# A four-layer graph network: the bias of layer 2's edge product moves from TensorE to VectorE

**Trace summary.** How to read it: one execution, slowest core, us unless ns; L and a number is a source line. 1 busy time by engine, 2 the same in 40 slices (tenths; PEclk the granted TensorE clock), 3 DMA queues, 4 the chain that set the end, 5 groups by cost and what they waited for, 6 DMA issues and landing times.

```text
span 5078.2 us, 115847 instructions
## 1 busy us (share of the span) xinstructions
PE 4459.0 (88%) x30257; PEld 2852.5 (56%) x30257; DVE 2712.5 (53%) x7659; ACT 2158.7 (43%) x4605; POOL 3208.0 (63%) x3346
## 2 busy tenths in 40 slices
PE   2898999997999989989999999999987888888883
PEld 1344444443444444447777777777766666666662
DVE  5233333332222222225666666666657888888886
ACT  2354545443444444436666666666651111111110
POOL 0777777775777777766555555555537766666661
PEclk6788888887888888879999999999988888888886
DMA  5454445544555555554444444444435555555552
GB/s 193 131 145 142 143 143 143 144 143 121 164 165 164 165 165 164 164 147 136 122 121 124 124 121 125 122 122 124 123 95 151 149 149 154 146 150 152 149 150 76
DMA packets 470943, 715.29 MB, mean 141 GB/s; under 512 B 154099, under 2 KB 363636, under 8 KB 470772
## 3 DMA queue, kind: packets, MB, share of 16 engines
q0 software_dynamic: 159936, 436.95, 30.4%
q1 hardware_dynamic: 185300, 142.92, 10.0%
q10 hardware_dynamic: 125664, 134.92, 8.3%
HBM read 598.82 MB, written 115.61 MB: 141 GB/s over the span
## 4 chain that ended last, share of the span: by engine, by line
PE 53%; issue 13%; POOL 9%; DVE 9%; DMA 9%; DVEq 2%; ACT 1%; SPq 1%; ACTq 0%; POOLq 0%
POOL rows L505 9%; PE ps_fold L596 6%; PE ps_sum L575 6%; PE ps_edge L620 5%; DMA rows<-table,idx 5%; PE ps_edge L630 4%; PE ps_edge L773 4%; PE ps_edge L647 3%; PE ps_edge L646 3%; PE ps_edge L642 3%; PE ps_edge L645 3%; DMA arena<-in_rbf 3%; PE ps_node L521 2%; PE ps_sum L584 2%; PE ps_node L522 2%
## 5 line engine op out<-in xcount | busy, mean ns | idle before, releaser
L505 POOL DMA_INDIRECT rows<-table,idx x3332 | 3205.7, 962 | 1685.4 <-issue 1016.3
L1345 ACT COPY parts<-ps_sum 96x256 f32<-96x256 f32 (+1 forms) x1176 | 427.3, 363 | 1820.9 <-PE ps_sum L584 969.5
L596 PEld LDWEIGHTS ps_fold<-stacked,parts 96*128 96x128 f32 (+1 forms) x4704 | 675.0, 206 | 467.3 <-issue 374.5
L596 PE MATMUL ps_fold<-stacked,parts 96*128 96x32 f32 (+1 forms) x4704 | 757.1, 286 | 145.3 <-DVE acc L978 120.8
L978 DVE TENSOR_TENSOR acc<-acc,ps_fold 128x64 f32 x1176 | 257.8, 219 | 856.8 <-PE ps_fold L596 768.4
L575 PE MATMUL ps_sum<-rows,hot 128*32 128x256 f32 x4998 | 611.9, 427 | 40.3 <-DMA rows<-table,idx 39.2
L1000 DVE SCALAR_TENSOR_TENSOR rows<-ps_edge,ew,rows 128x256 f32<-128x256 f32 x833 | 398.4, 483 | 431.1 <-PE ps_edge L647 401.2
L620 PE MATMUL ps_edge<-arena,m_sums 128*128 128x384 f32 (+1 forms) x882 | 494.3, 677 | 121.8 <-DMA arena<-in_rbf 121.5
L773 PE MATMUL ps_edge<-zeros,ident 128*128 128x512 bf16 x1764 | 575.5, 442 | 0.0
L647 PE MATMUL ps_edge<-wc_hi,split 128*128 128x256 f32 x1666 | 467.1, 280 | 0.0
L646 PE MATMUL ps_edge<-wc_lo,split 128*128 128x256 f32 x1666 | 466.9, 280 | 0.0
(11 more groups left out here) (186 smaller groups left out, 6715.3 us busy)
## 6 DMA issues: line engine op xcount, KB each, us to landing
r<-arena ACTq DMA_DIRECT2D x294, 192.0 KB
r_sb<-r SPq DMA_DIRECT2D x294, 192.0 KB
rows<-table,idx POOLq DMA_INDIRECT x3332
arena<-in_raw SPq DMA_DIRECT2D x496, 96.0 KB, 2.8
h_t_in<-h_t ACTq DMA_DIRECT2D x196, 128.0 KB
h_t<-h_new_t ACTq DMA_DIRECT2D x147, 128.0 KB
table<-t_out ACTq DMA_DIRECT2D x98, 128.0 KB
arena<-in_rbf SPq DMA_DIRECT2D x147, 48.0 KB
```

Of the source, the lines that this page charges most:

```text
L505: pool.indirect_dma_start(rows[:, t, :], None, table[l], bass.IndirectOffsetOnAxis(ap=idx[:, t:t + 1], axis=0)).then_inc(rows_in[k], 16)
L596: mm = pe.matmul(ps_acc[:, c, :], parts[0:n * WIN, k % 2, c * P:(c + 1) * P], stacked[0:n * WIN, :], start=True, stop=True, skip_group_che ...
L1345: act.copy(parts[0:n * WIN, k % 2, :], ps_parts[0:n * WIN, :]).then_inc(parts_out, 1)
```

**Old kernel.**

- median of three executions: 5080.38 us
- profiled execution: 5080.03 us
- its span: 5078.2 us
- TensorE busy, whole span: 4459.0 us (88%)
- VectorE busy, whole span: 2712.5 us (53%)
- ScalarE busy, whole span: 2158.7 us (43%)
- GpSimd busy, whole span: 3208.0 us (63%)
- first to last message operation of layer 2: 2294.5 to 3775.9 us

**Computes.**

```python
polarity = clip(edge_attr[:, 0:1], 0, 1)
e        = relu(raw @ W_e1.T + b_e1) @ W_e2.T + b_e2
edge_emb = (e * (polarity + 0.01)) @ W_le.T + b_le
msg      = relu(x[src] + edge_emb)           # x[src]: gathered rows
aggr     = segment_sum(msg, dst)             # 128 edges a tile
```

**Modification.** The matmul with the ones is taken out of every tile's z, which begins with the product of r instead. It is made once, ahead of layer 0, and copied to SBUF as `bias_all`, one row of bias on every partition. In every group of layer 2 VectorE first adds `gate * bias_all` to the gathered rows of each of the group's tiles, all of them ahead of the group's first message operation; it waits for the gathered rows, and each message operation then waits for its tile's addition too.

```diff
@@ pe_z
                 z = ps_z[:, t % 2, :]
-                pe.matmul(z, rounded(ones[:, :]), rounded(bc3[:, :]), start=True, stop=False)
                 cols = slice((t - t0) * P, (t - t0 + 1) * P)
                 for c in range(2):
-                    pe.matmul(z, rounded(r_hi[:, k % 2, c, cols]), rounded(wc_hi[:, c, :]), start=False, stop=False)
+                    pe.matmul(z, rounded(r_hi[:, k % 2, c, cols]), rounded(wc_hi[:, c, :]), start=(c == 0), stop=False)
@@ ve_msg
             ve.wait_ge(rows_in[k], (it + 1) * 16 * n)
             for t in range(t0, t0 + n):
+                ve.scalar_tensor_tensor(out=rows[:, t, :], in0=bias_all[:, :], scalar=ew[:, bass.ds(i * TPI + t, 1)],
+                                        in1=rows[:, t, :], op0=ALU.mult, op1=ALU.add).then_inc(biased, 1)
+            for t in range(t0, t0 + n):
+                ve.wait_ge(biased, i * TPI + t + 1)
                 ve.wait_ge(z_done, i * TPI + t + 1 + TPI)
+                pass_waits(ve)
                 ve.scalar_tensor_tensor(out=rows[:, t, :], in0=ps_z[:, t % 2, :], scalar=ew[:, bass.ds(i * TPI + t, 1)],
                                         in1=rows[:, t, :], op0=ALU.mult, op1=ALU.add).then_inc(z_read, 1)
@@ TensorE's program
                 for l in range(4):
+                    if l == 0:
+
+                        pe.wait_ge(s_bc, 48)
+                        pe.matmul(ps_edge[:, 2, 0:D], rounded(ones[:, :]), rounded(bc3[:, :]), start=True, stop=True).then_inc(bias_mm, 1)
                     if l == 2:
-                        pe.wait_ge(s_bc, 48)
+                        pe.wait_ge(bias_copied, 1)
@@ VectorE's program
                 ve.wait_ge(s_bc, 48)
+                ve.wait_ge(bias_mm, 1)
+                ve.tensor_copy(bias_all[:, :], ps_edge[:, 2, 0:D]).then_inc(bias_copied, 1)
```

More of the change, by code:

```diff
@@ L137, in build @@
         r3 = sb("r3_sb", [P, 2, MB * MW])
+        bias_all = sb("bias_all", [P, D])
         parts = sb("parts", [P, 2, D])
@@ L207, in build @@
         added = sem("added")
+        bias_mm = sem("bias_mm")
+        biased = sem("biased")
+        bias_copied = sem("bias_copied")
         relw_done = sem("relw_done")
```

**Estimate beforehand.** The prediction took the handover of two PSUM banks between TensorE and VectorE in layer 2's edge stage to decide: 140 us over 49 iterations plus 30 us of extra waits, on top of the time before, gave 5250 us, between 5175 and 5350.

**Outcome.** Change in run time: +3.4%.

| | before | after |
|---|---|---|
| median | 5078.77 us | 5252.23 us (5250.94 to 5255.36) |
| ratio | | 1.0343, 95% interval 1.0325 to 1.0361 |
| profiled execution | 5080.03 us | 5251.95 us |
| its span | 5078.2 us | 5250.1 us |
| TensorE busy | 4459.0 us (88%) | 4421.9 us (84%) |

The kernel became 3.4% slower. All of it came in layer 2's edge stage.

A forecast was written before the change was run, and what follows sets the result against it.

The forecast's parts named there:

- The main cause: Layer 2's edge stage: three bias operations, 1.28 us, precede a group's first message, so its PSUM bank frees later; 0.9 us late.
- the handover: TensorE and VectorE passing two PSUM banks to and fro in layer 2's edge stage: about +2.8 us an iteration, 140 us over 49.
- Extra waits in VectorE's queue: Layer 2's edge stage: added waits in VectorE's queue should cost some 0.1 us a group, 30 us.
- The granted clock: Layer 2's edge stage: TensorE's new idle time could lower its clock; ten per cent would give about 5350 us.
- TensorE's gain: Layer 2's edge stage: TensorE loses 833 matmuls that start about 0.12 us apart, 100 us at most.
- The way to the other side: Bias operations fit VectorE's idle time in nearly all groups, TensorE keeps 0.12 us in most tiles: near 5010 us; faster 0.06.

**Why the prediction was right in its time, and where it missed.**

Forecast were 5250 us, between 5175 and 5350, and slower with a chance of 0.90; measured were 5252.23 us. The main cause was the one named. That the sum met the time within 3 us is luck: it had the handover 21 us too high and 30 us for waits that did not show, and it left out 58 us of a slower clock.

**The main cause: right, and shown.** VectorE takes the edges in groups of three tiles of 128; for each tile TensorE makes a product in a PSUM bank, and VectorE's message operation reads it. The prediction said that the totals of work don't decide, but the place of the new operations: they stand in front of the group's first message, that message frees one of only two PSUM banks, and TensorE needs that bank for the third tile. In the trace of the changed kernel VectorE begins three bias operations of 1.27 us together while TensorE has been through with two tiles, and TensorE stands idle for 1.81 us until the first message has read its bank; in the kernel before that idle time was 0.41 us. With the same operations put between the messages, the first message first, the kernel took 5082.12 us, which is the time of before (ratio 1.0009, interval 0.9986 to 1.0031). Place and what follows from it are thus the whole of the 170 us; what the operations cost in any place is made up for by the matmuls taken out. With the operations in front of the messages and the ones' matmul kept besides, the kernel took 5257.12 us, so taking the matmul out is not what made it slower. The Trainium skill, in its page "Perfetto Trace Analysis", section "Matmuls", advises to rotate independent matmul groups through different PSUM banks so that reading one out overlaps the next one's matmuls. The trace agrees that the time lies there: with two banks for three tiles the overlap ended ahead of the third, where the 1.81 us are.

**The size of the handover: nearly right.** Forecast were +0.95 us in three groups of an iteration, +0.35 in one and -0.2 in two, together +2.8 us or 140 us over 49 iterations. In iterations in which the clock didn't fall the groups measured +1.0, +0.73 and +1.06, then +0.12, and -0.21 and -0.24: +2.43 us or 119 us. This step held best for the two groups where VectorE had waited long for its first message (1.46 and 1.30 us in the group's timeline before) and so had room for the bias operations: those became shorter, as said.

**Extra waits in VectorE's queue, 30 us: this step failed.** The prediction added 0.1 us a group for extra waits, a term that no run shows. In the changed kernel the three bias operations and the two messages follow one another without a gap (1.27 us from 3121.03, then 0.87 us from 3122.21), and without the falls of the clock the sum of the groups is under the forecast of 2.8 us even without this term.

**The granted clock: left out of the sum, and it should have been in it.** The prediction named a lower clock only as the way to the upper end of the range, as ten per cent over the whole stage (of 1482 us that would be 148 us, near 5400 and not the 5350 given). In fact the clock fell to 1.2 GHz in 36 of 49 iterations, for about 3.4 us each, shortly after the idle 1.81 us, and an iteration with a fall took 34.49 us in place of 32.87: 1.62 times 36 is 58 us. With twelve short matmuls in that idle time the clock stayed at 1.00 and the kernel took 5196.9 us, 55 us less. The Trainium skill, in its page "TensorE: Matmul & The Clock Gate", section "A second HAM failure mode: psum-queue depth-cycling", says that short idle times between matmul groups which cycle through PSUM banks can let the clock swing between its two levels, at a cost paid between the bursts. The trace agrees, with 36 falls where the kernel before had none past the stage's first two microseconds.

**TensorE's gain: a bound that was never reached.** The prediction gave 100 us at most for the matmuls taken out, 0.12 us each. With the bias left out on both engines the kernel took 5026.87 us, 56 us less than before. The groups' medians fell by what 10 of an iteration's 17 matmuls take; the other seven did not show in the time.

The account from the runs, with the kernel before at 5082.61 us (the changed kernel was measured in another session, in which the kernel before took 5078.77 us): taking the product out gives 56 us back; the added operations on VectorE cost 55 us even where they are placed between the messages (5026.87 to 5082.12); their place in front of the first message costs 115 us (5082.12 to 5196.9, the time of the changed kernel with its idle time filled); and the clock that falls because of it 55 us (5196.9 to 5252.23). The stage's trace has the last term at 58 us. The way to the other side that the prediction named, 5010 us, supposed that the operations fit into VectorE's idle time; even with the better order they did not make the kernel faster.

**What to carry to other kernels.**

Where two engines hand a few buffers to and fro, work that moves between them is to be costed by where it stands in the receiving engine's order, not by that engine's free time: put it behind the operation that frees a buffer, so that it runs while the other engine works. An idle time that a change opens on TensorE can have a second price, a slower clock after it, as here; look for short stretches of 0.50 in narrow windows, since a stage's mean of 0.96 hides them. A few useless matmuls in the gap can tell the two prices apart.

**What the runs showed of the hardware that was not expected.**

The clock falls in some iterations and not in others that look the same. In an iteration with a fall two matmuls on `q_t` behind the idle time took 1.06 us. In this one TensorE was idle for the same 1.81 us, and yet they took 0.60 us, at full clock:

```profile
2475.42 0.38 PE L648 MATMUL ps_edge<-wc_hi,split 128*128 128x256 f32 x1 [1.81 <-DVE rows L1008]
2476.85 0.60 PE L525 MATMUL ps_node<-w_all,q_t 128*128 128x256 f32 x2
```

Ahead of the third tile of group 4, the fifth of an iteration's six groups, TensorE was idle for about 1.8 us in 47 of the 49 iterations (the first two have less), and a fall followed in 36 of them. An idle time of about 1.6 us (with the product kept) was followed by one in 16 of 47, and the one cut to 0.49 us by the extra matmuls in none, though 1.21 us of idle time in group 0 and 0.93 us in group 3 stayed in that run. What tells the iterations with a fall from those without stays open; in the changed kernel, past the first three iterations, one without a fall follows after two to four with one.
